# Two layer norms around an FP4 feed-forward: means taken out by a centring matrix, variance as a sum of squares, a new order of the feed-forward work

**Trace summary.** One profiled execution on the slowest core, in us unless ns is written; L12 is line 12 of the kernel. 1 busy time (PEld: TensorE's weight loads), 2 busy tenths in 40 slices (PEclk: granted clock), 3 DMA queues, 4 the chain that ended last, 5 costly groups with the idle time before them and its releaser, 6 DMA issues. The chain is left out here.

```text
span 183.9 us, 2681 instructions; the slowest of 8 cores (182.8 to 184.0 us)
## 1 busy us (share of the span) xinstructions
PE 165.0 (90%) x906; PEld 73.9 (40%) x910; DVE 146.0 (79%) x223; ACT 133.0 (72%) x208; POOL 122.0 (66%) x112
## 2 busy tenths in 40 slices
PE   7999989879999799779779999899999997979991
PEld 2433333322341333231324326555555651734670
DVE  0397998499988399938496758999999998989953
ACT  2139796996769987559896889999999990244340
POOL 3204899429995717995129773999899994573263
PEclk9999999999999999999999999999999999999999
DMA  4750000000000000000006000253334340000001
GB/s 117 236 174 0 0 0 4 0 0 2 4 2 0 0 0 4 2 0 4 0 9 155 14 0 4 60 110 91 105 95 105 104 75 3 0 4 0 0 0 57
DMA packets 4844, 7.07 MB, mean 38 GB/s; under 512 B 672, under 2 KB 2272, under 8 KB 4832
## 3 DMA queue, kind: packets, MB, share of 16 engines
q1 hardware_dynamic: 4544, 6.67, 13.9%
q10 hardware_dynamic: 288, 0.25, 0.4%
HBM read 6.62 MB, written 0.29 MB: 38 GB/s over the span
## 5 line engine op out<-in xcount | busy, mean ns | idle before, releaser
L1268 POOL TENSOR_TENSOR weight<-weight,u_side 128x512 f32<-128x512 f32 (+1 forms) x24 | 43.6, 1825 | 22.2 <-ACT weight L776 12.6
L776 ACT ACTIVATE weight<-row_banks 128x1024 f32<-128x1024 f32 x48 | 46.5, 1022 | 9.5 <-PE row_banks L508 9.3
L1284 POOL TENSOR_TENSOR dt<-lag,xc 128x512 f32<-128x512 f32 x31 | 38.8, 1285 | 5.5 <-DVE lag L1068 4.7
L1048 DVE TENSOR_TENSOR weight<-weight,kd_banks 128x1536 f32<-128x1536 f32 (+1 forms) x24 | 35.2, 1481 | 4.0 <-ACT weight L776 4.0
L508 PE MATMUL row_banks<-a_diag,lag 32*128 32x512 f32 x192 | 35.8, 639 | 1.2 <-ACT weight L776 1.2
L580 PE MATMUL kd_banks<-dt,packed 128*128 128x512 f32 x62 | 29.0, 594 | 0.8 <-DVE dt L1090 0.8
L523 PE MATMUL kd_banks<-weight,b_sides 128*32 128x512 f32 x192 | 25.4, 603 | 3.1 <-POOL weight L1268 2.6
L1068 DVE TENSOR_TENSOR_SCAN lag<-weight,h,row_banks 128x512 f32<-128x512 f32 x22 | 26.7, 1255 | 0.0
L832 ACT ACTIVATE u_scaled<-u_tokens,b_tokens 128x256 f32<-128x256 f32 x54 | 23.0, 501 | 0.0
L823 ACT ACTIVATE weight<-dt,a_neg 128x512 f32<-128x512 f32 x32 | 21.2, 718 | 0.0
L975 DVE SCALAR_TENSOR_TENSOR xc<-kd_banks,packed,xc 128x512 f32<-128x512 f32 x24 | 17.9, 750 | 2.1 <-ACT xc L735 1.5
(11 more groups left out here) (152 smaller groups left out, 232.7 us busy)
## 6 DMA issues: line engine op xcount, KB each, us to landing
xc<-c_stage SPq DMA_DIRECT2D x16, 256.0 KB, 4.3
gate<-in_w_ffn SPq DMA_DIRECT2D x1, 560.0 KB, 3.6
pre_t<-in_x_pre SPq DMA_DIRECT2D x1, 512.0 KB, 6.3
pre_t<-in_x_pre SPq DMA_DIRECT2D x1, 257.5 KB, 3.2
seg_t<-in_x_seg SPq DMA_DIRECT2D x1, 257.5 KB, 3.8
x_res<-in_x_rows SPq DMA_DIRECT2D x1, 256.0 KB, 6.4
out<-out_rows SPq DMA_DIRECT2D x4, 64.0 KB, 1.5
w_in<-in_w_in ACTq DMA_DIRECT2D x1, 128.0 KB, 3.0
```

Source lines behind the costliest of these rows:

```text
L776: fn(weight[:, 2 * (n % N_RING) + two], row_banks[:, 2 * two:2 * two + 2].rearrange("p b t -> p (b t)"), ACT.Exp).then_inc(w_ready, 1)
L1048: V.tensor_tensor(w, w, by, ALU.mult).then_inc(v_weighted, 1)
L1268: G.tensor_tensor(w, w, by, ALU.mult).then_inc(p_weighted, 1)
L1284: G.tensor_tensor(prod_at(s, half), h_at(s, half), c_row_at(s), ALU.mult).then_inc(prod_ready, 1)
```

**Starting point.**

- median of 2 runs: 185.84 us
- profiled execution, its time: 185.94 us
- its span on the slowest core: 184.0 us

**Reference program.**

```python
def reference(...):                      # x: (2, 2048, 128)
    x = _layernorm(x + mamba(x))         # W_in, 4-tap conv, silu, 16-state scan, gate, W_out
    x = _layernorm(x + ffn(x))           # over the last axis, 128 wide, eps 1e-5
    return x
def mamba(x):
    ...
    y = y + xc * D_param
    y = y * silu(z)
    return y @ W_out
def ffn(x):                              # fp4_linear quantises both operands in blocks of 16
    gate = fp4_linear(x, w_gate)         # 352 wide
    y = fp4_linear(x, w_up)
    h = silu(gate) * y
    return fp4_linear(h, w_down)
def fp4_quant_dequant(x):
    scale = max(|block|) / 6, at least 1e-12
    return nearest(0, 0.5, 1, 1.5, 2, 3, 4, 6 to |x / scale|) * sign(x) * scale
def _layernorm(x): return (x - mean(x)) / sqrt(var(x) + 1e-5)
```

**Modification.** W_out, the residual x and the down weights are multiplied by the matrix C = I - 1/128, so that the sums in PSUM that the norms read have no mean. x is no longer loaded again by rows; its transposed copy `seg_t` is multiplied by C. ScalarE copies the sum to `x_mid` and squares it with a running sum; a 129th column holds sqrt(128 eps), so the sum is variance plus eps. W_out comes transposed and is multiplied by C in unit 21, as the down weights are. `norm_stats`, `norm_aggregate`, `centre` and `shift` go.

```diff
-            sp.dma_start(w_out[:, :, :], w_out_d).then_inc(res_loaded, 16)
-            sp.dma_start(x_res[:, :, :], x_rows.rearrange("(t p) d -> p t d", p=P)).then_inc(res_loaded, 16)
+            sp.dma_start(w_out_t[:, :], w_out_d).then_inc(w_out_loaded, 16)
...
 def turn_weights(n):
...
+                    block = w_quant[:, (n * FJ + j) * P:(n * FJ + j + 1) * P]
+                    if n < 2:
+                        last = turn(k_bank[n][:, j * P:(j + 1) * P], block, ident)
+                    else:
+                        last = mm(k_bank[0][:, j * P:(j + 1) * P], block, centring[:, :], start=True, stop=True)
+            def turn_w_out():
+                pe.wait_ge(w_out_loaded, 16)
+                pe.wait_ge(centring_ready, 1)
+                pe.wait_ge(u_kept, 1)
+                for half in range(NH):
+                    last = mm(k_bank[1][:, half * P:(half + 1) * P], w_out_t[:, half * P:(half + 1) * P], centring[:, :],
+                              start=True, stop=True)
+                last.then_inc(w_out_turned, 1)
 def out_proj(g):
-                mm(out_at[g], ident, x_res[:, g], start=True, stop=False)
+                mm(out_at[g], seg_t[:, HALO + g * P:HALO + (g + 1) * P], centring[:, :], start=True, stop=False)
...
+                last = mm(wide_out_at[g][:, DM:], ident, x1[:, g, DM:], start=True, stop=True)
 # TensorE, zeros: 16 products ahead of turn_qx(0) become
+            stay_warm(second_banks[-1][-1][:, :], 2)
+            stay_warm(second_banks[-1][-1][:, :], 2)
+            stay_warm(second_banks[-1][-1][:, :], 2)
+            stay_warm(second_banks[-1][-1][:, :], 2)
             turn_qx(0)
+            stay_warm(second_banks[-1][-1][:, :], 2)
+            turn_qx(1)
             gate_proj(0)
             up_proj(0)
 # ScalarE
+            def keep_x(g):
+                act.wait_ge(out_done, g + 1)
+                nc.scalar.copy(x_mid[:, g], out_at[g]).then_inc(centred[g], 1)
+            def square(g, which):
...
+                fn(squares[:, which, g], (wide_out_at, wide_down_at)[which][g], ACT.Square, scale=float(DM) ** -0.5,
+                   accum_out=variance[:, which, g:g + 1]).then_inc(squared[which][g], 1)
+            keep_x(0)
+            square(0, 0)
+            keep_x(1)
+            square(1, 0)
+            keep_x(2)
+            square(2, 0)
             abs_x(0)
...
+            norm_apply(0, 0)        # now behind silu_gate(2); the four stand among the steps of the hidden values
...
 # VectorE
-                V.bn_stats(stats[:, which, g], (out_at, down_at)[which][g]).then_inc(bn[which][g], 1)
-                    last = V.bn_aggr(mean_var[:, which, t], stats[:, which, t])
-                V.tensor_scalar(x_mid[:, g], out_at[g], mean_var[:, 0, g, 0:1], None, ALU.subtract).then_inc(centred[g], 1)
...
+            gate_y(0)
+            gate_y(1)
+            gate_y(2)
+            gate_y(3)
+            quantise_x1(vec, V, 0, 1)
...
+            quantise_x1(vec, V, 3, 7)
+            hidden(0, 0)
+            quantise_hid(vec, V, 0, 1)
...
 # GpSimd, inverse_deviation
-                G.tensor_tensor(to, mean_var[:, which, lo:hi, 1], eps[:, lo:hi], ALU.add).then_inc(var[which][g], 1)
-                G.tensor_tensor(to, to, minus_half[:, lo:hi], ALU.pow).then_inc(rstd_ready[which][g], 1)
-                    G.tensor_scalar(shift[:, which, lo:hi], mean_var[:, which, lo:hi, 0], rstd[:, which, lo:hi], -1.0,
-                                    ALU.mult, ALU.mult).then_inc(shift_ready[which][g], 1)
+                G.tensor_tensor(to, variance[:, which, lo:hi], minus_half[:, lo:hi], ALU.pow).then_inc(rstd_ready[which][g], 1)
```

More of the change, by code:

```diff
@@ L143, in mamba_ffn_program @@
         skip_diag = sb("skip_diag", [P, NH, P])
+        w_out_t = sb("w_out_t", [DM, DI])
         w_out = sb("w_out", [P, NH, DM])
+        centring = sb("centring", [DM, DM])
         gate_t = sb("gate_t", [P, FP])
@@ L173, in mamba_ffn_program @@
         y_gated = sb("y_gated", [P, NH, T])
-        x_res = sb("x_res", [P, TT, DM])
-        stats = sb("stats", [P, 2, TT, 6])
-        mean_var = sb("mean_var", [P, 2, TT, 2])
+        squares = sb("squares", [P, 2, TT, DM + 1])
+        variance = sb("variance", [P, 2, TT])
         rstd = sb("rstd", [P, 2, TT])
-        shift = sb("shift", [P, 2, TT])
-        x1 = sb("x1", [P, TT, DM])
+        x1 = sb("x1", [P, TT, DM + 1])
         x1_q = sb("x1_q", [P, TT, DM])
@@ L265, in mamba_ffn_program @@
         down_at = [tile_at(banks[0], g) for g, banks in enumerate(second_banks)]
+        wide_out_at = [banks[0][:, 0:DM + 1] for banks in first_banks]
+        wide_down_at = [banks[0][:, 0:DM + 1] for banks in second_banks]
         turn_h_at = [banks[0][:, 0:FP] for banks in first_banks]
@@ L276, in mamba_ffn_program @@
         ffn_loaded = sem("ffn_loaded")
-        res_loaded = sem("res_loaded")
+        w_out_loaded = sem("w_out_loaded")
+        centring_ready = sem("centring_ready")
+        w_out_turned = sem("w_out_turned")
+        w_out_kept = sem("w_out_kept")
         zeros_ready = sem("zeros_ready")
@@ L334, in mamba_ffn_program @@
         out_done = sem("out_done")
[L335 to L338, removed]
+        squared = [[sem(f"squared{i}_{p}") for p in range(len(GROUPS))] for i in range(2)]
         rstd_ready = [[sem(f"rstd_ready{i}_{p}") for p in range(len(GROUPS))] for i in range(2)]
@@ L533, in turn_weights @@
                     pe.wait_ge(u_kept, 1)
+                    pe.wait_ge(centring_ready, 1)
                 for j in range(FJ):
-                    last = turn(k_bank[n % 2][:, j * P:(j + 1) * P],
-                                w_quant[:, (n * FJ + j) * P:(n * FJ + j + 1) * P], ident)
-                last.then_inc(w_turned, 1)
+                    block = w_quant[:, (n * FJ + j) * P:(n * FJ + j + 1) * P]
[3 more added lines that the diff above has]
+                        last = mm(k_bank[0][:, j * P:(j + 1) * P], block, centring[:, :], start=True, stop=True)
+                last.then_inc(w_turned, 1)
+            def turn_w_out():
+                pe.wait_ge(w_out_loaded, 16)
+                pe.wait_ge(centring_ready, 1)
+                pe.wait_ge(u_kept, 1)
[3 more added lines that the diff above has]
+                last.then_inc(w_out_turned, 1)
             def turn_own_u():
@@ L569, in skip @@
             def skip(half):
-                pe.wait_ge(w_kept, 3)
-                pe.wait_ge(skip_ready, 1)
+                if half == 0:
+                    pe.wait_ge(w_kept, 3)
+                    pe.wait_ge(skip_ready, 1)
+                else:
+                    pe.wait_ge(w_out_kept, 1)
                 mm(y_bank[half][:, :], skip_diag[:, half], xc[:, half, tokens(SEG)], start=True, stop=False)
@@ L661, in _ @@
                     turn_bc(LOGITS[n])
-                if n in AT_TURN_W: turn_weights(2)
+                if n in AT_TURN_W:
+                    turn_weights(2)
+                    turn_w_out()
                 if n == AT_TURN_U: turn_own_u()
@@ L679, in _ @@
                         add(s, half)
-            pe.wait_ge(res_loaded, 32)
-            for g in range(len(GROUPS)):
-                out_proj(g)
+            out_proj(0)
+            out_proj(1)
+            out_proj(2)
+            out_proj(3)
             pe.wait_ge(y_ready, len(GROUPS))
-            stay_warm(second_banks[-1][-1][:, :], WARM_X[0])
+            stay_warm(second_banks[-1][-1][:, :], 2)
+            stay_warm(second_banks[-1][-1][:, :], 2)
+            stay_warm(second_banks[-1][-1][:, :], 2)
+            stay_warm(second_banks[-1][-1][:, :], 2)
             turn_qx(0)
+            stay_warm(second_banks[-1][-1][:, :], 2)
+            turn_qx(1)
             gate_proj(0)
             up_proj(0)
-            turn_qx(1)
             gate_proj(1)
+            up_proj(1)
             turn_qx(2)
-            up_proj(1)
             gate_proj(2)
+            up_proj(2)
+            pe.wait_ge(hid_ready[0], 1)
             turn_qx(3)
-            up_proj(2)
+            stay_warm(turn_h_at[0], 4)
             gate_proj(3)
+            pe.wait_ge(hid_ready[1], 1)
             up_proj(3)
[L697 to L705, removed]
+            stay_warm(turn_h_at[1], 2)
+            pe.wait_ge(hid_ready[2], 1)
+            stay_warm(turn_h_at[2], 2)
+            pe.wait_ge(hid_ready[3], 1)
+            turn_qh(0)
+            add_x1(0)
+            stay_warm(turn_h_at[3], 1)
+            down(0)
+            stay_warm(turn_h_at[3], 3)
+            turn_qh(1)
+            add_x1(1)
+            stay_warm(turn_h_at[3], 6)
             turn_qh(2)
             add_x1(2)
-            stay_warm(turn_h_at[3], WARM_DOWN[2][0])
+            down(1)
+            stay_warm(turn_h_at[3], 2)
             turn_qh(3)
             add_x1(3)
-            stay_warm(turn_h_at[0], WARM_DOWN[2][1])
+            stay_warm(turn_h_at[0], 2)
             down(2)
@@ L833, in scale_u @@
                 last.then_inc(u_scaled_ready, 1)
+            def keep_x(g):
```

(130 more changed lines are left out.)

33 lines of the change are left out of this document (6 added, 27 removed).

**Effect.** The edit saved 0.5% of the run time.

| | before | after |
|---|---|---|
| time, median | 185.9 us (16 runs) | 185.07 us (17 runs) |
| ratio after / before | | 0.995, 95% interval 0.9932 to 0.9967 |
| profiled execution: time, span of the slowest core | 185.94, 184.0 us | 185.24, 183.4 us |

The kernel is 0.5% faster, clear of noise and well within 2%. All eight cores of each profiled execution were cut at the same seven marks of VectorE's timeline. Each figure is the median of the eight cores, in us; in brackets, how far apart the cores lie where they differ by more than 0.1.

A forecast was written before the change was run, and what follows sets the result against it. From 155.8 us on, VectorE's list was taken as the bound, with TensorE's 16 zeros holding back x's turn midway. Terms 1.4 + 0.3 - 0.6 gave 1.1 us, leaned to 1.5 us: 184.3 us, range 182.6 to 185.8 us.

The forecast's parts named there:

- the likeliest case: Whole kernel: time within 2% of before, chance 0.85; faster by over 2% had 0.12, slower by over 2% had 0.03.
- the main step: Up to the end of VectorE's list: norm steps removed and fewer zeros ahead of x's turn gain 1.4 us.
- VectorE's removed steps (bn_stats, bn_aggr, centring) and the zeros lie on one path and don't add: Before the first hidden product: 2.2 us off VectorE and 1.8 us of zeros share one path, so gains don't add.
- the first hidden product comes 0.8 us earlier: Feed-forward start: product at 164.78 us comes about 0.8 us earlier, after ScalarE's copies, tiny products and x's last steps.
- VectorE's 2.2 us less: VectorE's list: four times bn_stats, bn_aggr and centring, about 0.2, 0.1 and 0.25 us each, 2.2 us in all.
- 0.6 us less behind it: From the first hidden product to the end of VectorE's list: 0.6 us less work left.
- The end gains 0.3 us: Kernel's end: sum of squares costs about the same as bn_stats and bn_aggr; GpSimd's eps addition goes, about 0.3 us.
- Unit 21 costs 0.6 us of 0.8 us of work: TensorE in unit 21: two more products, three turns become full products, 0.8 us; charged 0.6 us as nearly full.
- The price of a turn: TensorE in unit 21: a turn costs half of a product's 0.22 us.
- ScalarE as the danger, 0.3 us in each of four groups: ScalarE's magnitudes and silu held up 0.3 us per group; with unit 21 at 1.2 us, nothing gained, 186.4 us.
- The sum: Whole kernel: 1.4 + 0.3 - 0.6 = 1.1 us gained, leaned to 1.5 us.
- The lean from 1.1 to 1.5 us: Whole kernel: forecast gain raised to 1.5 us since the hidden steps may also stall less.

**Why the prediction was right or wrong.**

The measured time, 185.07 us, lies in the forecast range of 182.6 to 185.8 us, and the kernel is faster and within 2%, as the likeliest case said. The forecast was 184.3 us, a gain of 1.5 us; the medians moved by 0.83 us, from 185.9 to 185.07 us (ratio 0.995). Most steps were near; one size and the reason given for the main step were not.

**The main cause.** Before the change two paths to the first hidden product ended within 0.2 us of each other: TensorE's 16 products of zeros, which only hold its clock, and VectorE's list with the norm in it. Each hid most of what the other cost. With eight zeros less in the kernel before, the stretch from the first gating product to the first hidden product fell by only 0.11 us where the clock held, and on half of the cores the clock fell, so the kernel was 0.7 us slower. With the new norm and the new orders but the 16 zeros put back, that stretch was 0.80 us longer than before, about the 0.82 us that the products of the norm's sums ahead of the zeros now take more, and the gain was gone. With both cut it is 0.93 us shorter. The means taken out by the centring matrix, and ScalarE's copy and square of the sum, take the norm off VectorE, and its application can wait; with that, eight zeros less, and engine lists that fit each other, the feed-forward is 2.05 us shorter: 0.93 us up to the first hidden product, 0.52 us from there to VectorE's last FP4 step, 0.60 us from there to the last output row.

The lists matter as well. With VectorE alone back in its old order the first two stretches took 8.93 and 11.89 us, as before the change (8.91 and 11.87 us): VectorE's freed time became two waits of 0.94 and 1.26 us, and the kernel was 0.9 us slower than before. With the old norm in the new orders they took 11.46 and 11.33 us, and the kernel was 3.3 us slower (one placement of the old norm's steps was run, not the best one). What the new norm gives with all lists old was not run, so how the gain divides between norm and order stays open.

**Where the gain went.** Of the 2.05 us, 0.45 us is paid in unit 21, the one of the 24 units ahead of the scan in which TensorE is nearly full and now multiplies the down weights and W_out by the centring matrix: with these left plain that stage fell from 12.48 to 12.03 us and the kernel stood 1.82 us below before. Another 0.22 us is lost at the end, where SyncE's store issues now stand close together. That leaves 1.38 us, and 0.2 us more come from outside the profiled span. The medians show only 0.83 us of it. In the scan, whose work the change does not touch, the slowest core waits for the rows of C, which each scan step reads broadcast to 128 partitions: it took 44.23 us there in the profiled execution, the fastest core 43.04 us. With a fourth buffer for these rows in both kernels the scan took 43.0 to 43.1 us on every core and the kernels were 1.56 us apart.

Step by step:

- *VectorE's removed steps (bn_stats, bn_aggr, centring) and the zeros lie on one path and don't add; the first hidden product comes 0.8 us earlier.* Near in size: 0.93 us. But they were two paths side by side, as the runs with 8 and with 16 zeros show, and VectorE's 2.2 us less does not carry the gain alone. After the change TensorE bounds this stretch: its zeros cost 1.70 us less, and the products of the norm's sums 0.82 us more, which had no price in the forecast. That the lists of the engines must fit each other was not in it either.
- *0.6 us less behind it.* Near: 0.52 us; all 24 FP4 steps of x end before the first hidden product. One wait of 0.54 us for ScalarE remains.
- *The end gains 0.3 us.* Mis-sized: 0.60 us. From the first reader of the last group's sum to the last row it was 180.04 to 182.02 us, 1.98 us, and is now 179.90 to 181.28 us, 1.38 us. The forecast counted the eps addition of 0.20 us and took square and bn_stats for equal. But GpSimd runs two groups in one list, so the last group's addition and power also waited behind the other group's power, until 180.78 us; and square with sum takes less than bn_stats with bn_aggr.
- *Unit 21 costs 0.6 us of 0.8 us of work.* Near: 0.45 us of 0.85 us. The price of a turn, half of a product's 0.22 us, stood in none of the rows named for it, but the chain before has 0.12 us for one. The Trainium skill, "TensorE: Matmul & The Clock Gate", Terms, calls the transpose mode 4 times faster for FP32; here three turns took 0.47 us from start to start and three full products 0.78 us, 1.7 times. The measured ratio is the one that holds for this kernel.
- *ScalarE as the danger, 0.3 us in each of four groups.* It did not come: up to the first hidden product VectorE waited for ScalarE three times, 0.25, 0.19 and 0.17 us, off the chain of waits; the norm's application now stands among the hidden steps. The forecast's time for this case, 186.4 us, does not follow from its terms either: 1.7 us of gain less 1.2 us and 1.2 us is 0.7 us slower than 185.84 us, 186.5 us, not "nothing gained", and unit 21 had been put at 0.8 us of work, not 1.2 us.
- *The sum.* The terms gave 1.1 us and the stages 1.38 us: 0.05 us more up to VectorE's last FP4 step, 0.30 us at the end, 0.15 us less paid in unit 21, and 0.22 us lost at the stores, which had no term. The lean from 1.1 to 1.5 us rested on the hidden steps stalling less, and they did not (0.52 us against 0.6 us); that 1.5 us is near the 1.38 us of the stages is luck. The measured 0.83 us is below both, because stages of one core were taken for the time of the slowest of eight. No term stood for the wait for the rows of C, though the page before showed 256 KB a row and a landing of 4.3 us.

**What to carry to other kernels.**

When two paths to a result end together, shortening one shows nothing: here fewer zeros alone gave 0.11 us at best and the shorter VectorE list with the old zeros gave nothing. Products that only hold TensorE's clock must be cut together with the wait that they cover: sooner, the clock fell; later, they were the path. An engine's list must fit the others'; keep runs with one part of a change put back, to see which you were paid for, and one for each way in which it could be split. Read a change on many cores by stages that don't depend on transfers, and look at the slowest core too: the medians showed 0.83 us here, and 1.56 us with the transfers out of the way.

**What the runs showed of the hardware that was not expected.**

- One idle stretch of 1.39 us on TensorE, with little work around it, was followed by the lower clock on six of eight cores of the profiled execution, and on half of the cores over ten executions: granted 0.58 over the next 3 us in core 7, gate and up products at 1.30 and 1.38 us instead of 0.86 and 0.76 us.
- With the weights left uncentred, one core of 32 had a granted clock of 0.50 for 2 us behind an idle stretch of 1.16 us on TensorE at the end of the scan, where the last row of C came late, and its stretch up to the first hidden product took 9.61 us, not 7.98 us. Another core of the same execution with idle stretches of 0.96 and 1.37 us kept its clock.
- A sum on ScalarE is cheap: the square of 128 x 129 from PSUM took 0.28 us, the same as the plain copy of 128 x 128 (0.27 us), and the read of the accumulator 0.20 us, with the next instruction 0.09 us behind its start. The old application with scale and bias took 0.46 us, the new one with a scale alone 0.37 to 0.39 us.
- A product for a single column (128 x 1) is not free: two instructions, 0.28 us together, of which 0.12 us each time on the chain, 0.5 us over four groups.
- Store issues that come close together cost more in SyncE's queue, 0.43 us for the last where one alone took 0.33 us, and the last one began 0.11 us later behind its row; the gain of the last group was cut by 0.22 us for that.
